# Q and K as two fp32r parts in one half of the array, and the last scatters set between the masks

## The chip, the core and the metric

One NeuronCore of a Trainium2 chip runs the whole layer in one launch. The time is that of the device, from the first instruction to the last, in microseconds (us). The engines are TensorE (PE, its weight loads are listed as PEld), VectorE (DVE), ScalarE (ACT), GpSimd (POOL) and SyncE (SP, which issues most DMAs).

## What is computed

A layer on x of 8 x 1024 tokens with 256 features: layer norm, causal attention with 16 heads of 16 features (softmax in fp32, a mask of -1e30), and beside it a mixture of 8 experts (top 2, 1024 slots each, 1024 hidden units). The three are added.

```python
qkv = x @ w_qkv                                   # 256 -> 3 x 256, 16 heads of 16
scores = einsum('...hqd,...hkd->...hqk', q, k) / sqrt(256)
scores = where(tri(1024), scores, -1e30)
out = einsum('...hqk,...hkd->...qhd', softmax(scores), v) @ w_o
logits = relu(x @ rw1 + rb1) @ rw2 + rb2          # router; top 2 of 8
disp = zeros((8, 1024, 256)).at[ids, pos].add(x)  # tokens to their expert's slots
eo = relu(disp @ ew1 + eb1) @ ew2 + eb2
x = x + out + (eo[ids, pos] * probs).sum(over the two)
```

## The kernel before, in words

**Phase 1** goes over 16 blocks of 512 tokens. Of each it makes the transpose, the router's hidden layer and logits, V, and the four 128-row tiles of Q and K transposed. `first` (ACT), `rest` (DVE), `second` (ACT) and `third` (POOL) cut Q and K into three bf16 parts, and SP stores them to DRAM (`qk_parts`). POOL scatters each block's tokens into `disp` with eight indirect DMAs (`scatter`, L679), whose addresses come from DVE's `weights` and `positions`.

**Phase 2** goes over 32 units (`u`), one for each batch entry and group of four heads. A unit has 12 steps of four heads, which gives 48 slots. In a slot PE makes two score products. `s2_chunk` (L1389) is keys by queries for this unit and goes through ACT's exp (L871) into `pt`. `s1_chunk` (L1291) is queries by keys for the next unit, and DVE takes its maximum over the keys (`reduce`, L1110 with the causal mask on diagonal tiles, L1113 without). The negated maximum enters the second product as two more rows of the stack. Exps that hold the causal edge are masked by POOL (`mask`, L697). `av_step` (L1410) multiplies the exps of a whole step with V, four heads side by side in four column strips of the array, once in four slots. The stacks `ks`, `qs` hold six products of bf16 parts one below the other: 6 x 16 = 96 rows, and 98 with the two rows of the maximum. SP loads them from `qk_parts` (`load_stack`, L463), two units ahead.

Each unit also has one piece of expert work, 256 tokens of an expert (H: first layer, S: second layer; T: transpose; L1257 and L1416) and in some units a piece of the output projection (W, L1257). All of it is cut into matmuls of 128 x 256 and spread over the slots by `plan`, which charges each slot for its own matmuls and fills it up. Unit 0 gets its pieces only from slot 33 on. The order of every engine is written out; semaphores join them. Score banks are two for each product (`bS1`, `bS2`), so a product waits for the reader of the bank two slots back.

## Time and profile before

| | us |
|---|---|
| median of three runs (1818.73 to 1820.6) | 1820.44 |
| the profiled execution | 1822.64 |
| its span in the trace | 1820.9 |

The granted TensorE clock of the profiled execution was 0.979 on average. The page gives busy time by engine, and 40 slices of the span. Phase 1 takes the first 440 us, phase 2 the rest. A busy PE is not one that streams all the time, since the ends of matmuls are modelled: the starts are what can be read closely. In a timeline the first number is the start and the second the duration.

### The profile page before, as it was taken

The page shows a single profiled execution, that of the slowest core. Times are in us where ns is not written, and L with a number is a line of the kernel's source. Part 1 is how long each engine was busy: PE and PEld are TensorE (multiplying, and loading weights), DVE is VectorE, ACT ScalarE, POOL GpSimd, SP SyncE. Part 2 cuts the span into 40 slices and gives each one's busy share as a digit, 9 for nine tenths or more (in the row PEclk, how much of TensorE's full clock was granted, in tenths as well). Part 3 has the DMA queues.
Part 4 walks back from the last instruction along what each step waited for, and adds up shares of the span by engine and source line. Part 5 has one row for each costly group of instructions (what it writes and reads, how often), then busy time and mean ns, then how long its engine had stood idle before and what let it go on. Part 6 is the DMA issues. An engine that isn't in the chain of part 4 may idle for free.

```text
span 1820.9 us, 35681 instructions
## 1 busy us (share of the span) xinstructions
PE 1723.1 (95%) x12065; PEld 1101.4 (60%) x12065; DVE 1383.9 (76%) x4047; ACT 1158.0 (64%) x2425; POOL 824.9 (45%) x822
## 2 busy tenths in 40 slices
PE   5995999997899999999999999999999999999996
PEld 3874777775355566556555655665565556555654
DVE  5663777776578888888888888788888888887871
ACT  3552545454566777677677767776777777677774
POOL 5452555556333444354344344543544443444443
PEclk9997999998799999999999999999999999999998
DMA  9568555544343445454645544453545445444512
GB/s 317 179 181 207 174 166 158 161 137 135 75 92 65 89 82 102 74 98 80 114 78 91 100 74 89 76 109 68 100 83 106 80 91 100 72 91 74 82 38 35
DMA packets 158598, 196.76 MB, mean 108 GB/s; under 512 B 26619, under 2 KB 133507, under 8 KB 158288
## 3 DMA queue, kind: packets, MB, share of 16 engines
q1 hardware_dynamic: 134192, 172.63, 41.7%
q0 software_dynamic: 24224, 21.85, 8.0%
q8 instruction: 96, 1.57, 0.4%
q14 instruction: 86, 0.70, 0.1%
HBM read 112.80 MB, written 93.91 MB: 114 GB/s over the span
## 4 chain that ended last, share of the span: by engine, by line
PE 61%; DVE 3%; ACT 3%; issue 2%; DMA 2%; SPq 1%; POOL 0%; DVEq 0%; ACTq 0%; POOLq 0%
PE bank L1257 19%; PE bank L1389 15%; PE bank L1410 14%; PE bank L1291 12%; DVE bank L1110 2%; DMA xd<-disp 1%; ACT pt L871 1%; ACT hf L890 1%; PE bank L1416 1%; SPq L463 1%; DVE eo L1224 1%; DMA attc<-att 1%; ACT w2h L796 1%; SPq L546 0%; PE bank L1468 0%
## 5 line engine op out<-in xcount | busy, mean ns | idle before, releaser
L871 ACT ACTIVATE pt<-bank 128x512 f32<-128x512 f32 (+3 forms) x1536 | 746.2, 493 | 403.0 <-PE bank L1389 376.1
L1110 DVE CUSTOM_DVE_ANT_0 bank<-bank,causal 128x128 f32<-128x128 f32 (+3 forms) x1024 | 502.3, 498 | 188.2 <-PE bank L1291 174.8
L1389 PE MATMUL bank<-qs,ks 98*128 98x512 bf16 (+3 forms) x1536 | 520.2, 339 | 12.5 <-ACT pt L871 7.8
L1291 PE MATMUL bank<-ks,qs 96*128 96x512 bf16 (+3 forms) x1536 | 504.5, 331 | 14.0 <-DVE mxA L1110 7.2
L1113 DVE TENSOR_REDUCE mxB<-bank 128x1 f32<-128x512 f32 x512 | 348.9, 688 | 48.3 <-PE bank L1291 41.1
L1410 PE MATMUL bank<-pt,vh 128*32 128x512 f32 (+3 forms) x3072 | 329.3, 501 | 10.2 <-POOL pt L697 10.2
L1389 PEld LDWEIGHTS bank<-qs,ks 98*128 98x128 bf16 x1536 | 148.9, 97 | 307.6 <-ACT pt L871 218.6
L697 POOL TENSOR_SCALAR_AFFINE_SELECT pt<-pt 128x512 f32<-128x512 f32 x256 | 168.9, 660 | 365.9 <-ACT pt L871 365.9
L719 POOL TENSOR_TENSOR hl<-hf,hh 128x512 fp32r<-128x512 f32 x128 | 163.6, 1278 | 134.3 <-ACT hh L914 134.3
L1291 PEld LDWEIGHTS bank<-ks,qs 96*128 96x128 bf16 x1536 | 150.4, 99 | 49.2 <-DVE mxA L1110 17.7
L1257 PE MATMUL bank<-w2h,hl 128*128 128x256 f32 x512 | 177.6, 347 | 0.0
L1257 PE MATMUL bank<-dTh,w1h 128*128 128x256 f32 x512 | 171.3, 335 | 0.5 <-ACT hf L890 0.4
L1257 PE MATMUL bank<-w2h,hh 128*128 128x256 f32 x512 | 168.7, 329 | 2.1 <-POOL hl L719 1.4
L1257 PE MATMUL bank<-w2l,hh 128*128 128x256 f32 x512 | 170.0, 332 | 0.0
L726 POOL DMA_INDIRECT out_dram<-eo,tok x64 | 101.6, 1587 | 122.7 <-issue 120.4
L1257 PE MATMUL bank<-dTh,w1l 128*128 128x256 f32 x512 | 156.7, 306 | 0.0
L1257 PE MATMUL bank<-dTl,w1h 128*128 128x256 f32 x512 | 155.4, 304 | 0.0
L1410 PEld LDWEIGHTS bank<-pt,vh 128*32 128x32 f32 x3072 | 60.6, 108 | 122.8 <-issue 76.7
L822 ACT ACTIVATE hT<-bank,biasT 128x512 f32<-128x512 f32 x128 | 84.8, 686 | 60.6 <-PE bank L1263 60.6
L838 ACT ACTIVATE qst<-bank 128x512 bf16<-128x512 f32 x64 | 37.9, 593 | 118.9 <-PE bank L1263 118.8
L1257 PEld LDWEIGHTS bank<-w2h,hh 128*128 128x128 f32 x512 | 97.9, 191 | 18.6 <-POOL hl L719 2.0
L1257 PEld LDWEIGHTS bank<-w2h,hl 128*128 128x128 f32 x512 | 98.2, 192 | 17.4
(156 smaller groups left out, 3172.4 us busy)
## 6 DMA issues: line engine op xcount, KB each, us to landing
qk_parts<-qst SPq DMA_DIRECT2D x64, 384.0 KB, 2.6
ks<-qk_parts SPq DMA_DIRECT2D x192, 128.0 KB, 4.4
qs<-qk_parts SPq DMA_DIRECT2D x192, 128.0 KB, 7.1
v_ones<-vst SPq DMA_DIRECT2D x64, 256.0 KB, 3.4
wstage<-in_L_ffn_ew_dram SPq DMA_DIRECT2D x16, 1024.0 KB, 8.9
vh<-v_ones SPq DMA_DIRECT2D x32, 512.0 KB, 3.7
disp<-fill SPq DMA_DIRECT2D x8, 1088.0 KB, 11.8
xd<-disp SPq DMA_DIRECT2D x32, 272.0 KB, 8.4
```

The lines of the kernel that those rows point to most:

```text
L697: nc.gpsimd.affine_select(out=pt[s % 2][:, :, 0:P], in_=pt[s % 2][:, :, 0:P], compare_op=ALU.is_ge, fill=0.0, base=0, pattern=[[0, HG], [1 ...
L719: nc.gpsimd.tensor_tensor(hl[:, 2 * r:2 * r + 2, :], hf[r % 2][:, :, :], hh[:, 2 * r:2 * r + 2, :].bitcast(F32), ALU.subtract).then_inc(h_ ...
L726: nc.gpsimd.indirect_dma_start(out=outf, out_offset=bass.IndirectOffsetOnAxis(ap=tok[u % 2][:, r:r + 1], axis=0), in_=eo[r][:, :], in_offs ...
L822: nc.scalar.activation(hT[:, m, :], ringG[(14 * p + m) % 4][:, :], ACT.Relu, bias=biasT[:, RB + m:RB + m + 1]).then_inc(g_act, 1)
L838: nc.scalar.activation(qst[k][:, 0, :], ringG[(14 * p + 10 + k) % 4][:, :], ACT.Copy).then_inc(b1_done, 1)
L871: nc.scalar.activation(pt[s % 2][:, j, 0:nq], bS2[j % 2][:, 0:nq], ACT.Exp, scale=RS).then_inc(exp_done, 1)
L1110: nc.vector.tensor_tensor_reduce(bank, bank, causal[:, 512 - nk:512], 1.0, LOWEST, ALU.add, ALU.max, accum_out=dst).then_inc(s1_max, 1)
L1113: nc.vector.tensor_reduce(dst, bank, AX, ALU.max).then_inc(s1_max, 1)
L1257: return mm(dst, a, b, start=(first and t == 0), stop=(last and t == 2))
L1291: o = mm(bank[:, 0:nk], qs[g][0:KR, qt // 4, j, P * (qt % 4):P * (qt % 4 + 1)], ks[g][0:KR, kc, j, 0:nk], start=True, stop=True)
L1389: o = mm(bank[:, 0:nq], ks[g][0:KR + MROWS, kt // 4, j, P * (kt % 4):P * (kt % 4 + 1)], qs[g][0:KR + MROWS, c, j, q0 - 512 * c:512], start ...
L1410: o = mm(bAV[c][32 * j:32 * j + 32, q0 - 512 * c:512], vh[g % 2][:, kt, j, :], pt[s % 2][:, j, 0:nq], start=(kt == 0), stop=True, tile_pos ...
```

## The change

Q and K are cut into two fp32r parts (`PARTS` 2), and three products of parts make the stack: 3 x 16 = 48 rows, 50 with the maximum. `second`, `third` and their tiles are gone; `rest` writes the second part itself. The stack of an even group lies in partitions 0 to 49, that of an odd group in 64 to 113, two groups in one tile. So the two score products of a slot, which belong to neighbouring groups, use different halves of the array (a tile of 64 rows by 128 columns each); in the first unit's maxima alone all 128 rows are used, with zeros in the others. The slots are written in pairs: four score products in a row, then the step of V, then all the filling of both slots. `STEP1` is put in another order, so that both products of a slot have the same width. At block 3 only group 0 is loaded, and group 1 at block 14, after the last early maximum. The last block's `weights` and `positions` go into slots 1 and 3 of unit 0, its eight scatters in twos behind the masks at slots 3, 7, 11 and 15, and the splitting of the first expert's weights to slots 12 to 24.

```diff
-PARTS = 3
-TERMS_Q = (0, 0, 0, 1, 1, 2)
-TERMS_K = (0, 1, 2, 0, 1, 0)
+PARTS = 2
+TERMS_Q = (0, 0, 1)
+TERMS_K = (0, 1, 0)
...
-        STEP1 = [(q, 0) for q in range(4)] + [(4, 0), (4, 1), (5, 0), (6, 0), (7, 1), (7, 0), (6, 1), (5, 1)]
+        STEP1 = [(q, 0) for q in (3, 2, 1, 0)] + [(q, 0) for q in (4, 5, 6, 7)] + [(q, 1) for q in (7, 6, 5, 4)]
...
-                own.append((n2 + n1 + 4 * av) / 256)
+                own.append(0.9 + (max(n2, n1) + 4 * av) / 256)
...
+        LAST_ROWS = (3, 7, 11, 15)
+        W1_HIGH = (12, 13, 14, 16)
+        W1_LOW = (18, 20, 22, 24)
...
-                    for g in range(2):
-                        load_stack(ks[g], 1, TERMS_K, 0, g, qk_ready[g])
-                        load_stack(qs[g], 0, TERMS_Q, 0, g, qk_ready[g])
+                    load_stack(ks[0], 1, TERMS_K, 0, 0, qk_ready[0])
+                    load_stack(qs[0], 0, TERMS_Q, 0, 0, qk_ready[0])
...
                 if n == NB - 2:
+                    sp.wait_ge(s1_max, APART + 2 + NS * HG)
+                    load_stack(ks[0], 1, TERMS_K, 0, 1, qk_ready[1])
+                    load_stack(qs[0], 0, TERMS_Q, 0, 1, qk_ready[1])
                     store_max(0, 0, 0)
...
-                for k in range(4):
-                    third(n, k)
...
+                    if u == 0 and slot in LAST_ROWS:
+                        if slot == LAST_ROWS[0]:
+                            pool.wait_ge(slot_ready, NB)
+                            settled()
+                        i = LAST_ROWS.index(slot)
+                        scatter(NB - 1, i // 2, range(2 * (i % 2), 2 * (i % 2) + 2))
...
+                lo = HALF * (g % 2)
+                rows = slice(lo, lo + KR + MROWS)
+                o = mm(bank[:, 0:nq], ks[g // 2][rows, kt // 4, j, P * (kt % 4):P * (kt % 4 + 1)],
...
-                for slot in range(NS * HG):
-                    s, j = slot // HG, slot % HG
+                for slot in range(0, NS * HG, 2):
+                    s = slot // HG
...
-                    s2_chunk(u, s, j, g)
-                    if u + 1 < U:
-                        s1_chunk(u + 1, s, j, g1, bS1)
+                    for j in (slot % HG, slot % HG + 1):
+                        s2_chunk(u, s, j, g)
+                        if u + 1 < U:
+                            s1_chunk(u + 1, s, j, g1, bS1)
...
-                    if j == 3 and s > 0:
+                    if slot % HG == 2 and s > 0:
                         av_step(u, s - 1, g)
```

On PE, at the start of unit 5, the instructions before are (`qs,ks` and `ks,qs` the two score products, `pt,vh` the product with V, `w1h`, `w1l` the filling):

```order
2842 L1389 MATMUL bank<-qs,ks 128x512
2843 L1291 MATMUL bank<-ks,qs 128x128
2844 L1257 MATMUL bank<-dTh,w1h 128x256
2845 L1257 MATMUL bank<-dTl,w1h 128x256
2846 L1257 MATMUL bank<-dTh,w1l 128x256
2847 L1257 MATMUL bank<-dTh,w1h 128x256
2848 L1389 MATMUL bank<-qs,ks 128x512
2849 L1291 MATMUL bank<-ks,qs 128x128
2850 L1410 MATMUL bank<-pt,vh 32x128 x4
2851 L1468 MATMUL bank<-ident,mxBr 16x128
2852 L1257 MATMUL bank<-dTl,w1h 128x256
```

The same place on PE now:

```order
2835 L1384 MATMUL bank<-qs,ks 128x512
2836 L1284 MATMUL bank<-ks,qs 128x512
2837 L1384 MATMUL bank<-qs,ks 128x512
2838 L1284 MATMUL bank<-ks,qs 128x512
2839 L1405 MATMUL bank<-pt,vh 32x128 x4
2840 L1248 MATMUL bank<-dTh,w1h 128x256
2841 L1248 MATMUL bank<-dTl,w1h 128x256
2842 L1248 MATMUL bank<-dTh,w1l 128x256
2843 L1463 MATMUL bank<-ident,mxBr 16x128
```

The four score products now stand in a row with equal widths, and the filling of both slots stands behind the product with V, where a score product had followed it.

On POOL, between the last blocks and the first masks of unit 0, before (L672 is `third`, L691 splits expert weights, L679 scatters, L697 masks):

```order
73 L672 TENSOR_TENSOR qst<-res,qst 128x512 x4
74 L691 TENSOR_TENSOR w1l<-wstage,w1h 128x512 x4
75 L679 DMA disp<-fill,slot 8192x272 x8
76 L697 AFFINE_SELECT pt<-pt 128x4x128 x5
77 L691 TENSOR_TENSOR w2l<-wstage,w2h 128x512 x3
```

And on POOL now:

```order
59 L697 AFFINE_SELECT pt<-pt 128x4x128
60 L679 DMA disp<-fill,slot 8192x272 x2
61 L697 AFFINE_SELECT pt<-pt 128x4x128
62 L679 DMA disp<-fill,slot 8192x272 x2
63 L697 AFFINE_SELECT pt<-pt 128x4x128
64 L679 DMA disp<-fill,slot 8192x272 x2
65 L697 AFFINE_SELECT pt<-pt 128x4x128
66 L679 DMA disp<-fill,slot 8192x272 x2
67 L691 TENSOR_TENSOR w1l<-wstage,w1h 128x512 x4
```

The first mask no longer stands behind twelve other instructions, and the last three of the first four have two scatters ahead of each.

## Rows read from the trace of the kernel before

**Rows 1.** The page, part 1: busy time, share, instructions.

```profile
PE 1723.1 (95%) x12065; PEld 1101.4 (60%) x12065; DVE 1383.9 (76%) x4047; ACT 1158.0 (64%) x2425; POOL 824.9 (45%) x822
```

**Rows 2.** Busy time by stretch: length, PE, PEld, DVE, ACT, POOL, clock, DMA share, GB/s.

```profile
142.00:166.00 24.00, 1.86 (x9) 1.39 (x8) 3.14 (x11) 0.60 (x1) 2.98 (x3) 0.61 1.05 261
...
441.00:471.00 30.00, 13.59 (x67) 3.99 (x71) 15.13 (x53) 9.97 (x23) 17.07 (x18) 0.55 0.63 130
```

**Rows 3.** Busy time by stretch, in phase 2.

```profile
1000.00:1200.00 200.00, 197.65 (x1482) 119.31 (x1481) 166.19 (x488) 142.03 (x313) 88.31 (x87) 1.00 0.50 87
```

**Rows 4.** One line's instructions: L1468, one a unit; first and last start.

```profile
L1468 PE MATMUL bank<-ident,mxBr x32: 273/278/278, 443.4 to 1766.9; 128*16 128x128 f32 x32
```

**Rows 5.** Timeline of PE in unit 12: start, duration, instruction.

```profile
1003.37 0.28 PE L1257 MATMUL bank<-w2h,hh 128*128 128x256 f32 x1
1003.49 0.28 PE L1257 MATMUL bank<-w2l,hh 128*128 128x256 f32 x1
1003.61 0.34 PE L1389 MATMUL bank<-qs,ks 98*128 98x384 bf16 x1
1003.79 0.38 PE L1291 MATMUL bank<-ks,qs 96*128 96x512 bf16 x1
1004.10 1.07 PE L1410 MATMUL bank<-pt,vh 128*32 128x512 f32 x8
1005.10 0.28 PE L1389 MATMUL bank<-qs,ks 98*128 98x256 bf16 x1
```

**Rows 6.** Timeline of PE a few slots later, where the next unit begins.

```profile
1010.78 0.39 PE L1389 MATMUL bank<-qs,ks 98*128 98x512 bf16 x1
1011.00 0.22 PE L1291 MATMUL bank<-ks,qs 96*128 96x128 bf16 x1
1011.03 0.36 PE L1257 MATMUL bank<-dTh,w1h 128*128 128x256 f32 x1
1011.23 0.28 PE L1257 MATMUL bank<-dTl,w1h 128*128 128x256 f32 x1
...
1011.81 0.22 PE L1291 MATMUL bank<-ks,qs 96*128 96x128 bf16 x1
1011.96 0.43 PE L1410 MATMUL bank<-pt,vh 128*32 128x128 f32 x8
1012.32 0.28 PE L1468 MATMUL bank<-ident,mxBr 128*16 128x128 f32 x1
```

**Rows 7.** Timeline of PE in phase 1: column strips, then fp32r products of 512 columns.

```profile
116.23 1.47 PE L1353 MATMUL bank<-hT,rw2p 128*32 128x512 f32 x12
117.63 0.50 PE L1261 MATMUL bank<-xTh,wqh 128*128 128x512 f32 x1
117.97 0.40 PE L1262 MATMUL bank<-xTl,wqh 128*128 128x512 f32 x1
118.20 0.39 PE L1263 MATMUL bank<-xTh,wql 128*128 128x512 f32 x1
```

**Rows 8.** Timeline of PE's weight loads at the same place.

```profile
117.63 0.19 PEld L1261 LDWEIGHTS bank<-xTh,wqh 128*128 128x128 f32 x1 [0.84 <-issue]
117.74 0.19 PEld L1262 LDWEIGHTS bank<-xTl,wqh 128*128 128x128 f32 x1
```

**Rows 9.** Timeline of the DMA issues of SP around 136 us, and of DVE.

```profile
136.10 3.05 SPq L463 DMA_DIRECT2D ks<-qk_parts  x6
...
143.38 0.49 SPq L444 DMA_DIRECT2D xb<-in_L_attn_x_dram  x1
...
162.19 1.40 DVE L984 BATCH_NORM_STATS2 stats<-xb 128x6 f32<-128x256 f32 x4 [23.71 <-DMA xb<-in_L_attn_x_dram]
```

**Rows 10.** Timelines of POOL and of PE where phase 2 begins.

```profile
446.25 4.95 POOL L691 TENSOR_TENSOR w1l<-wstage,w1h 128x512 fp32r<-128x512 f32 x4
451.36 0.99 POOL L679 DMA_INDIRECT disp<-fill,slot  x1 [0.16 <-issue]
...
460.33 0.97 POOL L679 DMA_INDIRECT disp<-fill,slot  x1 [0.30 <-issue]
...
462.02 1.94 PE L1410 MATMUL bank<-pt,vh 128*32 128x512 f32 x8 [9.57 <-POOL pt L697]
```

More of the change, by code:

```diff
@@ L89, in layer_kernel @@
         RB = 8 * MH
-        qs = [sb(f"qs{i}", [P, 2, HG, 512], BF16) for i in range(2)]
-        ks = [sb(f"ks{i}", [P, 2, HG, 512], BF16) for i in range(4)]
+        HALF = P // 2
+        qs = [sb("qs0", [P, 2, HG, 512], F32R)]
+        ks = [sb(f"ks{i}", [P, 2, HG, 512], F32R) for i in range(2)]
         wstage = sb("wstage", [P, 2048])
@@ L96, in layer_kernel @@
         mxBr = sb("mxBr", [P, HG * 4])
-        mparts = [sb(f"mparts{i}", [16, MROWS, P], BF16) for i in range(2)]
+        mparts = [sb(f"mparts{i}", [16, MROWS, P], F32R) for i in range(2)]
         banks = [ctx.enter_context(nc.psum_tensor(f"bank{i}", [P, 512], F32)) for i in range(8)]
@@ L118, in layer_kernel @@
         vst = sb("vst", [P, TB, NH, 32], F32, p1)
-        qst = [sb(f"qst{i}", [P, PARTS, BLK], BF16, p1) for i in range(4)]
-        res = [sb(f"res{i}", [P, BLK], F32, p1) for i in range(4)]
+        qst = [sb(f"qst{i}", [P, PARTS, BLK], F32R, p1) for i in range(4)]
         fill = sb("fill", [P, 8, ROW], F32, p1)
@@ L659, in _ @@
             nc.gpsimd.tensor_tensor(wol[:, :, :], wos[:, :, :], woh[:, :, :].bitcast(F32), ALU.subtract)
-            for i in range(4):
-                o = nc.gpsimd.memset(ks[i][:, :, :, :].bitcast(F32), ONES2)
+            nc.gpsimd.memset(qs[0][:, :, :, :].bitcast(F32), 0.0)
+            for i in range(2):
+                o = nc.gpsimd.memset(ks[i][:, :, :, :].bitcast(F32), 1.0)
             o.then_inc(k_ones, 1)
@@ L667, in settled, with scatter @@
                 pool.sem_inc(pool_passed, 1)
-            def third(n, k):
-                pool.wait_ge(b2_done, 4 * n + k + 1)
-                nc.gpsimd.tensor_tensor(qst[k][:, 2, :], res[k][:, :], qst[k][:, 1, :],
-                                        ALU.subtract).then_inc(split_done, 1)
-            def scatter(n, k):
+            def scatter(n, k, tiles):
                 p = n % PB
-                for t in range(TB):
+                for t in tiles:
                     nc.gpsimd.indirect_dma_start(
@@ L743, in _ @@
                     inverse_deviation(n + 2)
[L744 to L752 removed]
+                if n < NB - 1:
+                    pool.wait_ge(slot_ready, n + 1)
+                    settled()
+                    for k in range(2):
+                        scatter(n, k, range(TB))
             pool.wait_ge(added, 16)
@@ L839, in first @@
                                              ).then_inc(b1_done, 1)
[L841 to L852 removed]
+                    for k in range(4):
+                        first(k)
                     act.wait_ge(gap_ready, n + 1)
                     nc.scalar.activation(one["egap"][:, :], one["gap"][:, :], ACT.Exp).then_inc(e_done, 1)
[L855 to L860 removed]
             act.sem_inc(exp_done, 2)
@@ L929, in _ @@
                         high_w(b + 1, w, w1_ld, w1_hi, w1h)
-                    w2_at = 32 if u == 0 else 4
+                    if u == 0 and slot in W1_HIGH:
+                        high_w(0, W1_HIGH.index(slot), w1_ld, w1_hi, w1h)
+                    w2_at = 36 if u == 0 else 4
                     if g == 0 and 0 <= slot - w2_at < 4:
@@ L1163, in _ @@
             rest(NB - 1, 3)
-            weights(NB - 1)
-            positions(NB - 1)
             def attend(u, g, c, stage):
@@ L1234, in _ @@
                         reduce(u + 1, slot // HG, slot % HG, (u + 1) % 2, bS1)
+                    if u == 0 and slot == 1:
+                        weights(NB - 1)
+                    if u == 0 and slot == 3:
+                        positions(NB - 1)
                     for k in after(u, slot, "PTSM", 1):
```

82 lines of the change are left out of this document (30 added, 52 removed).

## The prediction

> **What bounds the kernel now.** I read the page's busy shares first: PE is busy 95% of the span, DVE 76%, ACT 64% [rows 1]. The table by stretches says where that holds: in phase 2 PE is busy 197.65 of 200 us at full clock, DVE 166.19, ACT 142.03 [rows 3]. Outside that stretch there are two holes. In one of 24 us from 142 us on, PE does 1.86 us of work at a DMA share above one; in one of 30 us from 441 us on it does 13.59 us, at a clock of 0.55 [rows 2]. The first unit's tail and the last unit matter little. So three things are to be priced: a unit of phase 2, and the two holes.
>
> A unit lasts (1766.9 - 1012.32) / 18 = 41.9 us: L1468 stands once at each unit's start, the last at 1766.9 and unit 13's at 1012.32 [rows 4, 6]. DVE works 0.83 of it, 34.8 us, and ACT 0.71, 29.7 us [rows 3]. Those two are the floors if PE became free.
>
> PE's own sum for a unit comes from the distances between starts, since the ends are modelled. A score product of 512 columns takes 0.22 to 0.23 us, of 384 0.18, of 256 0.12, a filling matmul of 256 columns 0.12 [rows 5, 6]; for 128 columns I take 0.07, from the same scale. Each of the two products comes 24 times with 512 columns and 8 times each with 384, 256 and 128: 2 x (24 x 0.227 + 8 x (0.174 + 0.120 + 0.067)) = 16.7 us. The product with V takes 1.00 us at 512 columns and 0.36 at 128 until the next score product starts, 0.78 and 0.58 between by the same slope, 9.4 us in its twelve steps; and the score product ahead of it takes 0.15 us for 128 columns in place of 0.07, so entering costs 0.09, 1.1 us in twelve [rows 5, 6]. The filling is 108 matmuls on average (96 for the expert, 12 for the output projection), 13.0 us, and 0.6 us of transposes. One thing more: behind a 128-column score product the second filling matmul starts 0.23 us after that product (1011.23 against 1011.00), not 0.19 [rows 6], some 0.3 us a unit. Sum 41.1 us against 41.9 measured. The other 0.8 us are waits. PE streams nearly without a gap, and what the change does to PE's sum it does to the time.
>
> **Part 1, the pairing of score products.** Both products of a slot have the same width now and lie in different halves. If they stream together, a slot costs its width once. I take the fp32r rate from the filling, which is fp32r and takes 0.12 us for 256 columns like bf16 [rows 5]: no loss from the type. A weight load is another matter. In bf16 it hides behind 0.07 us. In fp32r it doesn't, by the 0.04 us above, so it lasts some 0.11 us and a 128-column slot costs 0.11. Slots: 24 x 0.231 + 8 x (0.178 + 0.124 + 0.112) = 8.8 us, with 4 ns for the second start. Saving on this term: 16.7 - 8.8 = 7.9 us a unit.
>
> **Part 2, what the halves cost.** The array changes its tiling twice for each pair, from whole to halves and back. No row of before shows that for halves, but column strips do. Leaving strips for a bf16 score product costs 1005.10 - 1004.10 = 1.00 us for a group that streams four passes of 0.213; entering costs 0.09, and the two passes take little besides, so leaving costs 0.10 [rows 5, 6]. Leaving them for fp32r costs more: I give L1261 the same 0.10 us, and then L1262 stands 0.34 us behind it in place of the 0.23 from L1262 to L1263 [rows 7]. The weight load of L1261 begins only when the strips are done, at 117.63, while that of L1262 runs early [rows 8]. So a change of tiling ahead of an fp32r load costs 0.10 + 0.11 = 0.21 us, and 0.10 ahead of a small one. Bounds: zero if halves need no change, 0.21 if they behave as strips do. I take 0.21, as it is the only row with the same type and load. A unit has about 23.5 entries into halves at 0.21 (4.8 us), 11.5 exits straight to filling at 0.21 (2.4 us), twelve entries to V at 0.09 (1.1 us), and twelve exits from V, which now go to fp32r filling in place of a bf16 product, at 0.21 (2.5 us).
>
> PE's sum after: 8.8 + 4.8 + 2.4 + 1.1 + 2.5 + V without its exits 8.3 + filling and transposes 13.6 = 41.5 us. With the same 0.8 us of waits that is 42.3, 0.4 us **more** than now. DVE's floor of 34.8 lies well below, so DVE and ACT hide their bursts of two. Over the 30 units from 1 to 30: +12 us. Unit 31 has no first products, thus no pairing, and still the changes; ACT's chain covers part of it: +4 us (0 to +6).
>
> The Trainium skill (TensorEngine Tiling (Array Packing), Key Properties) says that changing the tiling mode, not just the tile, drains the engine, and counts 64 x 128 as a mode of its own. The rows show it for strips; for halves it rests on the page alone.
>
> **Part 3, phase 1.** `second` and `third` leave ACT and POOL, which aren't the bound there: free. `qk_parts` grows from 6 to 8 bytes a value, hidden under PE except in the hole. At 136 us SP still issues stacks of group 1, so block 6's x is issued at 143.38, and DVE waits 23.71 us for it while the DMA engines are full [rows 2, 9]. Twelve of 24 stack loads and half their bytes go away, 1.5 MB. SP is free some 9 us earlier, and 1.5 MB read and written at the 261 GB/s of that stretch are 11.5 us. I take -10 us (-5 to -15). The same 1.5 MB return at block 14, where nobody waits before unit 0: free.
>
> **Part 4, the start of phase 2.** Now PE waits for the first mask until 462.02: POOL first splits four weight tiles (4.95 us) and issues eight scatters (451.36 to 461.3) [rows 10]. Afterwards the mask goes first. But DVE's last `weights` and `positions`, about 8 us, still stand between early maxima, and each of the next three masks has two scatters of 1.3 us ahead, so POOL needs 3.2 us a step and 13 us for four. I count the hole from 20 us of wait to about 10: -10 us (-4 to -16). Late next are the weights of the second layer, whose load waits for the split that moved to slots 18 to 24.
>
> **Sum.** 1822.6 (profiled) - 10 - 10 + 12 + 4 = 1818.6 for such an execution; the median of the runs lies 2.2 us lower, so 1816.4. The last digits mean nothing here; I say **1815 us**, with its own range 1780 to 1850 (0.02 us more or less on 60 changes in 31 units is 37 us).
>
> **Rivals.**
> *Changing to halves is cheap.* If the loads hide and only the 0.10 remains, 47 loads of 0.11 go, 5.2 us: PE's sum is 36.3, and with DVE at 34.8 the unit will lose some 1.3 us in mutual waits, 37.6. That is -4.3 x 30 = -129 against now, in all 1822.6 - 20 - 129 - 2 = 1671. If there is no drain either, PE needs 33 us, DVE is the bound, a unit lasts 36.3 and the time is 1632. For it: strips share rows with nothing, halves are another direction of the array, and no row shows them. Against it: rows 7 and 8. The Trainium skill (TensorE: Matmul & The Clock Gate, The mechanism) has a rule for it: weight loads are pulled ahead of running matmuls when their row groups don't conflict. Chance 0.36.
> *The halves load one after the other.* Then a pair needs four loads in a row, 0.44 us, before its last product streams. By the loads of 0.11 a pair of 512 columns takes 0.10 more, of 384 0.16, narrower ones 0.22: 12 x 0.10 + 4 x 0.16 + 8 x 0.22 = 3.6 us a unit, **slower**, 1815 + 108 = 1923. It decides from where two loads outlast one stream, below 512 columns. For it: no row shows two 128-column loads at once. Against it: the strips' loads overlap. Chance 0.13.
> *The products don't stream together.* The saving of 7.9 us falls away: 1815 + 31 x 7.6 = 2050. Against it: four strips stream together, x8 in 1.07 us [rows 5]. Chance 0.07.
> *The holes stay as they are*, by a late x or a late second-layer weight, with units as forecast: 1835. Chance 0.04.
>
> **Chances.** Forecast 0.40, of which faster by over 0.2% 0.21, within 0.2% 0.05, slower 0.14. With the cheap change (0.36, faster) and the slower cases (0.24): faster 0.57, same 0.05, slower 0.38. The 0.2% is about what a measurement of this kernel can tell from no change. The range 1625 to 1870 leaves out the two dear cases.
>
> **What will show it.** In the timeline of PE: the second product of a slot starting within 0.02 us of the first (together), and the first of a pair 0.2 us late behind filling (change of tiling and load) or not. The distance of L1463 from unit to unit: 42 us by the forecast, 37 to 38 by the cheap change, 46 by serial loads. Around 142 us the wait for x should fall to some 12 us, and around 450 us PE's first V product should start near 452. I am wrong if a pair of 512-column slots with its changes costs other than 0.46 + 0.42 us.

## The result and the profile after

| | before, us | after, us |
|---|---|---|
| median of four runs each | 1820.52 (1818.73 to 1822.17) | 2211.61 (2195.13 to 2215.6) |
| the profiled execution | 1822.64 | 2214.73 |
| its span | 1820.9 | 2213.0 |
| mean granted TensorE clock | 0.979 | 0.857 |

The ratio is 1.213, 95% interval [1.208, 1.218]. The change costs 391 us where I forecast a gain of 5. Where two runs of one kernel lie more than 1.5% apart, the faster one, which has the higher clock, is the one compared.

The page, part 1, and the row of part 2 with PE's granted clock in tenths:

```profile
PE 2034.7 (92%) x12065; PEld 1281.2 (58%) x12065; DVE 1281.4 (58%) x4047; ACT 1082.9 (49%) x2361; POOL 751.9 (34%) x757
...
PEclk9999999969789888989888888887888888979976
```

Beside [rows 1], DVE and ACT do less work in all, and PE is busy 312 us more with as many instructions. A high busy share says little here: the clock is between 6 and 9 tenths through all of phase 2.

Busy time by stretch, for the stretches of [rows 2, 3] and for the last unit (columns as there):

```profile
142.00:166.00 24.00, 13.72 (x69) 10.95 (x66) 10.29 (x42) 3.87 (x7) 1.04 (x1) 0.79 0.82 288
...
441.00:471.00 30.00, 28.36 (x121) 11.17 (x117) 18.82 (x48) 15.25 (x33) 12.44 (x13) 0.50 0.61 110
1000.00:1200.00 200.00, 185.36 (x1142) 110.04 (x1141) 126.84 (x376) 109.73 (x249) 67.16 (x66) 0.87 0.46 75
2127.00:2213.00 86.00, 70.97 (x291) 41.59 (x287) 8.25 (x18) 28.60 (x64) 20.60 (x20) 0.60 0.16 22
```

One line's instructions, L1463 (L1468 in [rows 4]), one a unit:

```profile
L1463 PE MATMUL bank<-ident,mxBr x32: 270/415/415, 431.5 to 2127.7; 128*16 128x128 f32 x32
```

**Where the time went.** I cut the span at the starts of this line: 431.5, 501.3 and 2127.7 us for units 0, 1 and 31 as against 443.4, 512.7 and 1766.9. Phase 1 got 11.9 us shorter. Unit 0 lasts 69.8 us in place of 69.3. The thirty units between last 1626.4 us in place of 1254.2, 54.2 each in place of 41.8. From the last start to the end it is 85.3 us in place of 54.0. That is -11.9 + 0.5 + 372.2 + 31.3 = 392.1, the whole difference of the spans. So nearly all of it is 12.4 us a unit, thirty times.

**A pair at full clock is as forecast.** The timeline of PE, then of its weight loads, at a pair of 512 columns:

```profile
1453.22 0.50 PE L1384 MATMUL bank<-qs,ks 50*128 50x512 f32 x1
1453.22 0.73 PE L1284 MATMUL bank<-ks,qs 48*128 48x512 f32 x2
1453.56 0.39 PE L1384 MATMUL bank<-qs,ks 50*128 50x512 f32 x1
1453.88 0.38 PE L1248 MATMUL bank<-dTh,w1h 128*128 128x256 f32 x1
1454.11 0.28 PE L1248 MATMUL bank<-dTl,w1h 128*128 128x256 f32 x1
...
1454.58 0.28 PE L1248 MATMUL bank<-dTh,w1l 128*128 128x256 f32 x1
1454.79 0.49 PE L1384 MATMUL bank<-qs,ks 50*128 50x512 f32 x1
```

```profile
1453.22 0.18 PEld L1384 LDWEIGHTS bank<-qs,ks 50*128 50x128 f32 x1
1453.22 0.18 PEld L1284 LDWEIGHTS bank<-ks,qs 48*128 48x128 f32 x1
1453.33 0.19 PEld L1384 LDWEIGHTS bank<-qs,ks 50*128 50x128 f32 x1
...
1453.88 0.19 PEld L1248 LDWEIGHTS bank<-dTh,w1h 128*128 128x128 f32 x1 [0.37 <-issue]
```

The two products of a slot start together, and so do their loads. From the first product to the second slot it is 0.34 us, from there to the filling 0.32, to the next filling 0.23, and 0.21 from the last filling into the next pair. These are 1.10 us with two filling products of 0.12 in them: a pair with its changes costs 0.86 us, where I had 0.46 + 0.42 = 0.88. The 0.34 is the distance that [rows 7] show from L1261 to L1262, the first two fp32r products behind column strips: 0.23 and one load of 0.11 that isn't hidden. The same 0.11 comes once more behind the first filling product.

**The clock is not.** Busy time in steps of 4 us, through the end of one unit (the next begins at 1487.5) and around the wait for xd in it:

```profile
1477.00:1481.00 4.00, 4.00 (x28) 1.98 (x29) 2.44 (x11) 2.19 (x6) 0.63 (x1) 1.00 0.00 0
1481.00:1485.00 4.00, 3.42 (x27) 1.46 (x19) 2.68 (x15) 1.00 (x4) 1.82 (x3) 0.78 0.00 0
1485.00:1489.00 4.00, 4.00 (x23) 2.65 (x23) 1.41 (x4) 1.08 (x2) 1.03 (x2) 0.50 0.02 0
1489.00:1493.00 4.00, 4.00 (x18) 2.72 (x15) 2.73 (x9) 2.11 (x5) 0.63 (x1) 0.50 0.02 4
1493.00:1497.00 4.00, 4.00 (x31) 2.78 (x30) 2.68 (x10) 3.04 (x8) 1.45 (x2) 0.94 0.42 135
...
1509.00:1513.00 4.00, 2.45 (x18) 0.99 (x16) 2.83 (x5) 1.61 (x4) 1.89 (x2) 1.00 0.99 121
1513.00:1517.00 4.00, 0.96 (x4) 0.72 (x4) 0.24 (x2) 0.00 (x0) 2.83 (x2) 0.62 0.58 78
1517.00:1521.00 4.00, 4.00 (x14) 2.36 (x13) 2.89 (x5) 2.66 (x6) 1.29 (x1) 0.50 0.04 8
```

The granted clock falls from 1.00 (2.4 GHz) to 0.50 (1.2 GHz) in two places of a unit. One is behind the narrow slots at its end. The timeline of PE there:

```profile
1481.63 0.38 PE L1248 MATMUL bank<-w2h,hl 128*128 128x256 f32 x1
1481.94 0.32 PE L1384 MATMUL bank<-qs,ks 50*128 50x128 f32 x1
1481.94 0.32 PE L1284 MATMUL bank<-ks,qs 48*128 48x128 f32 x1
...
1482.69 0.33 PE L1384 MATMUL bank<-qs,ks 50*128 50x128 f32 x1 [0.31 <-ACT pt L859]
1483.29 0.47 PE L1284 MATMUL bank<-ks,qs 48*128 48x128 f32 x1 [0.27 <-DVE mxB L1099]
1483.29 0.47 PE L1384 MATMUL bank<-qs,ks 50*128 50x128 f32 x1
```

In the 1.35 us from 1481.94 to 1483.29 PE starts five products of 128 columns, and it waits 0.31 us for ACT and 0.27 us for DVE to give banks back. The other place is behind a wait for the transfer of xd: of 8 us from 1509 on PE is busy 3.41. In the kernel before the clock is 1.00 on average from 500 to 1700 us.

The table of waits of PE from 600 to 2000 us (total, times, longest), and the page's chain by engine:

```profile
PE bank L1411 <- DMA xd<-disp: 49.5, 19, 6.0
PE bank L1405 <- POOL pt L697: 36.4, 22, 4.0
PE bank L1384 <- ACT pt L859: 7.3, 25, 0.3
...
PE 61%; DMA 20%; SPq 5%; issue 5%; DVE 4%; POOL 3%; ACT 2%; POOLq 0%; DVEq 0%; ACTq 0%
```

In the kernel before, DMA has 2% of the chain and SPq 1%, and PE waits 0.7 us for xd from 600 to 1760. The transfer of xd is issued behind the loads of both stacks on SP in both kernels. Two things about it are new: its transposes stand in slots 20 to 31 of a unit in place of 27 to 36, and it lands 13.5 us after its issue in place of 8.4 (medians), with the stacks ahead of it landing late too (11.8 in place of 7.1 for `qs`, with as many bytes). The waits themselves are small against 12.4 us a unit. What they do to the clock has to be tried.

### The profile page after: what moved, and what is told of

Same layout as the page of the kernel before. It is cut to its first block, busy times and chain, and to the rows that moved or that the text cites. A ratio compares the mean times of both kernels' runs of the same rounds, so it can differ in the third digit from the quotient of the medians.

```text
span 2213.0 us, 35309 instructions
## 1 busy us (share of the span) xinstructions
PE 2034.7 (92%) x12065; PEld 1281.2 (58%) x12065; DVE 1281.4 (58%) x4047; ACT 1082.9 (49%) x2361; POOL 751.9 (34%) x757
## 4 chain that ended last, share of the span: by engine, by line
PE 61%; DMA 20%; SPq 5%; issue 5%; DVE 4%; POOL 3%; ACT 2%; POOLq 0%; DVEq 0%; ACTq 0%
PE bank L1248 18%; DMA xd<-disp 14%; PE bank L1384 13%; PE bank L1405 10%; PE bank L1252 4%; DMA out_dram<-wob 4%; PE bank L1254 4%; PE bank L1253 4%; PE bank L1284 3%; SPq L465 3%; SPq L552 2%; DMA xb<-in_L_attn_x_dram 2%; POOL pt L697 1%; PE bank L1346 1%; PE bank L1411 1%
## 5 line engine op out<-in xcount | busy, mean ns | idle before, releaser
L859 ACT ACTIVATE pt<-bank 128x512 f32<-128x512 f32 (+3 forms) x1536 | 692.7, 491 | 775.4 <-PE bank L1384 772.4
L1099 DVE CUSTOM_DVE_ANT_0 bank<-bank,causal 128x512 f32<-128x512 f32 (+3 forms) x1024 | 488.1, 506 | 425.3 <-PE bank L1284 422.9
L1284 PE MATMUL bank<-ks,qs 48*128 48x512 f32 (+4 forms) x1536 | 599.7, 455 | 11.1 <-DVE mxB L1099 6.2
L1384 PE MATMUL bank<-qs,ks 50*128 50x512 f32 (+3 forms) x1536 | 577.1, 452 | 15.2 <-ACT pt L859 9.7
L1405 PE MATMUL bank<-pt,vh 128*32 128x512 f32 (+3 forms) x3072 | 376.7, 567 | 39.7 <-POOL pt L697 39.4
L697 POOL TENSOR_SCALAR_AFFINE_SELECT pt<-pt 128x512 f32<-128x512 f32 x256 | 184.1, 719 | 597.7 <-ACT pt L859 596.5
L1384 PEld LDWEIGHTS bank<-qs,ks 50*128 50x128 f32 x1536 | 276.5, 212 | 166.5 <-issue 60.9
L1284 PEld LDWEIGHTS bank<-ks,qs 48*128 48x128 f32 (+1 forms) x1536 | 281.5, 208 | 56.1 <-DVE mxB L1099 30.4
L1248 PEld LDWEIGHTS bank<-w2l,hh 128*128 128x128 f32 x512 | 106.9, 209 | 108.2 <-issue 107.8
L1248 PEld LDWEIGHTS bank<-dTh,w1h 128*128 128x128 f32 x512 | 125.6, 245 | 63.1 <-issue 55.1
L1248 PEld LDWEIGHTS bank<-dTh,w1l 128*128 128x128 f32 x512 | 125.7, 246 | 39.7 <-issue 39.5
## 6 DMA issues: line engine op xcount, KB each, us to landing
qs<-qk_parts SPq DMA_DIRECT2D x96, 256.0 KB, 11.8
wstage<-in_L_ffn_ew_dram SPq DMA_DIRECT2D x16, 1024.0 KB, 11.8
disp<-fill SPq DMA_DIRECT2D x8, 1088.0 KB, 11.8
xd<-disp SPq DMA_DIRECT2D x32, 272.0 KB, 13.5
```

What stands on the lines that cost most here:

```text
L697: nc.gpsimd.affine_select(out=pt[s % 2][:, :, 0:P], in_=pt[s % 2][:, :, 0:P], compare_op=ALU.is_ge, fill=0.0, base=0, pattern=[[0, HG], [1 ...
L859: nc.scalar.activation(pt[s % 2][:, j, 0:nq], bS2[j % 2][:, 0:nq], ACT.Exp, scale=RS).then_inc(exp_done, 1)
L1099: nc.vector.tensor_tensor_reduce(bank, bank, causal[:, 512 - nk:512], 1.0, LOWEST, ALU.add, ALU.max, accum_out=dst).then_inc(s1_max, 1)
L1248: return mm(dst, a, b, start=(first and t == 0), stop=(last and t == 2))
L1284: o = mm(bank[:, 0:nk], qs[g // 2][rows, qt // 4, j, P * (qt % 4):P * (qt % 4 + 1)], ks[g // 2][rows, kc, j, 0:nk], start=True, stop=True)
L1384: o = mm(bank[:, 0:nq], ks[g // 2][rows, kt // 4, j, P * (kt % 4):P * (kt % 4 + 1)], qs[g // 2][rows, c, j, q0 - 512 * c:512], start=True, ...
```

## Experiments

**Theory**, read from these rows: the tiling costs what I forecast, but PE has thinner stretches and more waits, and behind each the granted clock falls to half. **Rivals**: the changes of tiling cost more than the one pair shows; the loss is in bursts of two slots alone; it is in the fp32r loads. All "unit" figures below are the mean distance from unit 1's start to unit 31's; before 41.8, after 54.2. Experiments 2 to 6, 8 and 9 start from the kernel of the first, 7 and 10 to 12 from the kernel before.

**1. The load of xd first.** SP issues `load_disp(u + 1)` right behind V's load, ahead of `pack` and of the stacks.

```diff
@@ SP, per unit
+                if 0 < u < U - 1:
+                    s, v = f_end(chunk_use(u))
+                    sp.wait_ge(s, v)
+                    load_disp(u + 1, (u + 1) % 2)
                 if u:
                     pack(u - 1, 1)
```

> The changed kernel, with SP's load of the next chunk of expert rows (xd) issued ahead of the stacks of Q and K and of the move of the attention rows, right behind the load of V. In the changed kernel the load lands 13.5 us after its issue (8.4 before), the transposes of it stand earlier, and PE waits for it for 6 us or so in most units, after which the clock stands at half for 10 to 20 us. Clock theory (idle time and thin stretches take TensorE's clock down, and half clock is the larger part of the loss): the wait goes (2 us a unit) and one of two falls of the clock in a unit with it (4 to 5 us a unit), 2212 falls to 2000 to 2050 us, mean clock from 0.857 to above 0.91. Rival, dear halves (the changes of tiling and the loads in them are the loss): only the wait goes, 2150 us or more, the clock hardly moves.

Measured 2137.56 us, ratio 1.174 [1.163, 1.185], unit 51.8, clock 0.864. The wait for xd is gone from PE's table of waits, and 74 us with it; issued first, xd lands in 3.9 us. The clock hardly rose, so my 2000 to 2050 missed, and the time lies near the rival's 2150: this wait was not what kept the clock low.

**2. More work in the thin slots.** 21 useless fp32r products of 256 columns a unit, three ahead of slots 0, 36, 38, 40, 42, 44 and 46.

```diff
+                if 4 * s + j in (36, 38, 40, 42, 44, 46, 0) and u + 1 < U:
+                    for _ in range(3):
+                        mm(bank[:, 0:C], woh[:, 0, 0:P], woh[:, 0, :], start=True, stop=True)
```

> e1 with 21 useless fp32r matmuls of 256 columns a unit, three ahead of the score products of slots 0, 36, 38, 40, 42, 44 and 46, into the score bank that the product then overwrites. They add 21 x 0.12 = 2.5 us of streaming to each unit. Clock theory: the clock falls at a unit's end because these slots have narrow products, little filling and as many pauses for tiling as the wide ones; more work there holds it, some 10 us at half clock a unit become 5, so the kernel gets FASTER than e1 by 2 to 3 us a unit, 60 to 90 us in all, mean clock above 0.97. Rivals (direct cost of halves, waits): slower than e1 by 2.5 x 31 = 77 us.

Measured 2048.19 us, ratio 1.125 [1.112, 1.137], unit 48.7, clock 0.961: **89 us faster with 2.5 us more work in a unit**. The stretch from 1000 to 1200 us of the first experiment, and of this one:

```profile
1000.00:1200.00 200.00, 192.07 (x1149) 111.98 (x1147) 124.00 (x387) 106.59 (x246) 70.63 (x70) 0.83 0.41 70
```

```profile
1000.00:1200.00 200.00, 192.67 (x1371) 117.68 (x1369) 136.16 (x420) 118.36 (x275) 77.31 (x77) 1.00 0.49 80
```

PE is busy for the same time in both; only the clock differs, and how much comes through. No rival gives this sign. The useless products also give DVE and ACT time, but that is little: between the starts of units 1 and 31 PE is idle for 61.3 us in the first experiment and for 57.8 in this one. The clock is large enough: its mean over these units goes from 0.86 to 0.98. If all work at half clock took twice its time, that would be worth up to some 190 us (an estimate from the two clocks and spans), and the units lose 92 us with 75 us of work added.

**3. Whole array, constants.** Both score products over all 128 rows of a constant fp32r tile, one after the other; the scores are left out.

```diff
-                rows = slice(lo, lo + KR + MROWS)
-                o = mm(bank[:, 0:nq], ks[g // 2][rows, kt // 4, j, P * (kt % 4):P * (kt % 4 + 1)],
+                rows = slice(0, P)
+                o = mm(bank[:, 0:nq], woh[rows, 0, 0:P], ...
```

> e1 with both score products taken over all 128 rows of the array, so no half and no change of tiling there; for that they multiply a constant tile (w_o's high part) by itself, same type fp32r, same column counts, same order, same waits, loads and bursts. The scores are left out thus. By the rows of before PE's sum for a unit is 16.7 for the products + 0.7 for loads behind narrow ones + 1.1 + 2.5 for entering and leaving V + 8.3 V + 13.6 filling = 42.9 us, with 0.8 us of waits 43.7, total 1850 to 1880 us. Clock theory: the clock stays above 0.97, as there are no pauses around the score products, and this is FASTER than e1 by over 100 us although PE streams 7.9 us more in each unit. Rival, planner or waits (the bursts of two and the thin slots do it without any tiling): the clock falls here too, 1950 us or more.

Measured 1971.09 us, ratio 1.082 [1.075, 1.090], unit 47.2, clock 0.986. Streaming each product by itself beats streaming both together by 166 us. The clock theory's sign and clock came true, its 1850 to 1880 did not: the time fits the rival's 1950 or more. PE waits 24.1 us for POOL's masks and 20.3 for DVE's maxima from 600 to 1900 us, against 0.6 and 7.1 in the kernel before. So there is a loss that has nothing to do with halves; these waits are under 2 us of the 3.5 that a unit takes over my 43.7, and the rest isn't shown.

**4. Halves, bf16 constants.** As the first, with a constant bf16 tile as both operands; the scores are left out.

```diff
-                o = mm(bank[:, 0:nq], ks[g // 2][rows, ...], qs[g // 2][rows, ...], ...)
+                o = mm(bank[:, 0:nq], cz[rows, 0:P], cz[rows, 0:nq], start=True, stop=True)
```

> e1 with the products in halves as in the change, but on a constant bf16 tile: the scores are left out. The loads of weights then take 0.025 us in place of 0.11. If the exposed fp32r loads are what makes the halves dear, PE's sum falls from 41.5 to 38.7 us a unit (0.11 less on 23.5 entries). Clock theory: less time for loads is still a pause for each change, so the clock falls as in e1 or more, and the time is within 60 us of e1 less 2.6 x 31 = 80, 1900 to 1980 us. Rival, loads alone: 1740 us with the clock above 0.95. The second slot of a pair should start 0.23 us after the first, not 0.335.

Measured 2027.17 us, ratio 1.113 [1.105, 1.121], unit 48.4, clock 0.90. The second slot of a pair now stands 0.22 us behind the first in place of 0.33. The gain is 110 us, less than either forecast, and the clock is still low.

**5. Single slots in halves.** The first experiment's kernel with slots one by one.

```diff
-                for slot in range(0, NS * HG, 2):
+                for slot in range(NS * HG):
-                    if slot % HG == 2 and s > 0:
+                    if j == 3 and s > 0:
```

> The kernel of the first experiment (load of xd first), but with the slots one by one: two score products, the V step once in four slots, the filling of this slot, as in the kernel before. The halves are entered and left once a slot in place of once a pair. Theory A (each change of tiling ahead of an fp32r load costs PE 0.21 us, whatever stands around it): about 20 more pairs of changes a unit at some 0.42 us, less the burst waits of pairs (1 to 2 us a unit): +6.5 to +8 us a unit over 52.05, so 58.5 to 60 and 2340 to 2380 us in all. Theory B (the loss is mostly from the bursts of two slots, which make DVE, POOL and PE wait for each other): single slots gain, unit below 51, 2100 us or less. Theory C (thin stretches with changes drop the clock): on top of A the narrow slots have as many changes per product as they can, mean clock below the 0.864 of the first experiment, and over 2380 us.

Measured 2099.53 us in the profiled execution, with unit 49.7 and clock 0.935; the other run took 2157.14 at 0.903. With one run to compare there is no interval. It isn't shown to be slower than pairs, though the array changes its tiling twice as often: theory A's 2340 missed by 240, C's lower clock didn't come, and B's forecast (unit below 51, 2100 us or less) was met. The timeline of PE shows why the price of tiling is right all the same:

```profile
1198.41 0.49 PE L1385 MATMUL bank<-qs,ks 50*128 50x512 f32 x1
1198.41 0.50 PE L1285 MATMUL bank<-ks,qs 48*128 48x512 f32 x1
1198.84 0.39 PE L1249 MATMUL bank<-w2h,hh 128*128 128x256 f32 x1
1199.07 0.28 PE L1249 MATMUL bank<-w2l,hh 128*128 128x256 f32 x1
1199.18 0.29 PE L1249 MATMUL bank<-w2h,hl 128*128 128x256 f32 x1
1199.40 0.49 PE L1385 MATMUL bank<-qs,ks 50*128 50x512 f32 x1
```

From 1198.41 to 1199.40 PE streams 0.213 us of scores and three times 0.12 of filling; the other 0.42 is the way into the halves and out again. 36 slots pay that and twelve pay 0.12 more than before ahead of V, about 16 us a unit, against the 8.2 or so that streaming together saves: 41.1 + 16 - 8.2 is 48.9, and waits and a clock a little under full are left for the rest of the 49.7. A single slot takes 0.43 us to its filling and a pair 0.34 + 0.32, so the second slot of a pair adds 0.23, the stream of its width: its load is hidden. PE's waits for ACT, POOL and DVE are 14 us in 1300, and from 1000 to 1600 us the clock is 0.97 to 0.99. Pairs halve the price of tiling, and lose as much by waits and clock: between the starts of units 1 and 31 PE is idle for 61.3 us in the first experiment and for 15.8 here, and the clock there is 0.86 and 0.96. So the number of changes of tiling alone doesn't set the clock. The clock does fall in its last unit, to 0.55.

**6. Filling spread to the narrow slots.** The planner charges each slot 2.2 and each V step 1.8 more, so filling moves from wide slots to narrow ones; the work is the same.

```diff
-                own.append(0.9 + (max(n2, n1) + 4 * av) / 256)
+                own.append(2.2 + (max(n2, n1) + 4 * av) / 256 + (1.8 if av else 0))
```

> The kernel of the first experiment (load of xd first), with the planner charging what the trace of the changed kernel shows: a slot of the pair costs its width once, and 2.2 units of 256 columns for its changes of tiling, a V step 1.8 more, so that more filling falls to the narrow slots 36 to 47 and less to the wide ones. No work is added or removed. Theory A (PE's clock falls in the stretch of narrow slots with little filling): the clock rises towards the 0.961 that useless products there gave, and without those products' 2.5 us of work: unit 46.5 to 49.5 us, 1975 to 2070 us. Theory B (where the filling stands is indifferent, the loss is in the changes and waits): 2137 us within 25, clock about 0.864.

Measured 2085.91 us, ratio 1.145 [1.141, 1.150], unit 50.7, clock 0.907. It lies between the two forecasts: the same work in another place is 52 us faster and the clock rises, but the bursts still wait for their readers (PE is idle for 69 us between the starts of units 1 and 31). Almost half of the gain stands in the last unit, which falls from 87.9 to 62.8 us as its clock rises from 0.56 to 0.89. It supports the clock theory in sign, and in size for that unit alone.

**7. The kernel before, in pairs.** Only the order: four products, V, the filling of both slots.

```diff
-                for slot in range(NS * HG):
-                    s, j = slot // HG, slot % HG
+                for slot in range(0, NS * HG, 2):
+                    s = slot // HG
```

> The kernel before, with one edit: slots in pairs, so that four score products stand in a row, then the V step, then the filling of both slots. bf16 stacks over 98 rows of the whole array, nothing else changed: no halves, no fp32r loads, no late scatters. It measures what the order in pairs costs by itself. The prediction's step (DVE and ACT hide their bursts of two): 1820 within 10 us. Rival (bursts of two with only two banks a product make PE wait for DVE's maxima and ACT's exps, 1.5 to 2.5 us a unit, as the third experiment's waits suggest): 1865 to 1900 us. Clock at 0.97 or above by both.

Measured 1887.38 us, ratio 1.036 [1.033, 1.040], unit 44.0, clock 0.982. PE's waits in this kernel from 600 to 1800 us, then in the kernel before from 600 to 1760:

```profile
PE bank L1389 <- ACT pt L871: 17.2, 51, 0.7
```

```profile
PE bank L1389 <- ACT pt L871: 5.5, 8, 0.7
```

The order in pairs costs 2.2 us a unit at full clock. That isn't all bursts. Behind V there is now fp32r filling where a bf16 product stood, and the second filling product starts 0.22 to 0.23 us behind the first in place of 0.12. V takes 1.00 us to what follows, as before. The timeline of PE behind a step of V:

```profile
1200.73 0.39 PE L1257 MATMUL bank<-w2h,hl 128*128 128x256 f32 x1
1200.96 0.28 PE L1257 MATMUL bank<-w2h,hh 128*128 128x256 f32 x1
```

Twelve such exits are 1.2 to 1.3 us a unit, a price that my part 2 held. About 1 us is left for the bursts: the banks are two for each product, a burst of two slots needs both back at once, and ACT and DVE don't hide it. The table of waits has 0.4 us a unit of that.

**8. Whole array, bf16 constants.** The third experiment's kernel with the bf16 tile; the scores are left out.

```diff
-                o = mm(bank[:, 0:nq], woh[rows, 0, 0:P], ...
+                o = mm(bank[:, 0:nq], cz[rows, 0:P], cz[rows, 0:nq], start=True, stop=True)
```

> Completes a square of four: the third experiment's kernel (pairs, both products over the whole array of 128 rows) with the constant operand in bf16 in place of fp32r; the scores are left out, so its output is not the layer's. fp32r in halves 2137, bf16 in halves 2027, fp32r over the whole array 1971. If the two losses simply add (halves -166 us from fp32r to fp32r, type -110 us from halves to halves), it gives 1861 us, unit 43.8. If the type costs nothing where the halves aren't used (a load of 0.11 us hides behind a stream of 0.22): 1960. If the order in pairs costs nothing beside halves and type: 1820 to 1835.

Measured 1946.89 us, ratio 1.069 [1.066, 1.072], unit 46.5, clock 0.98. The losses don't add: bf16 gains 24 us over the whole array and 110 us in halves. That is as the prices above have it: a load of 0.11 us stands open behind each change of tiling, and the halves bring some 24 more such changes ahead of a score product, 2.6 us a unit or 80 us in all (an estimate). The rest of the 110 would be clock. It stands 60 us above the seventh, which has the same pairs, type and array. What is left between them is the new `STEP1`, the planner's charge (0.9 a slot, one width), the load of xd, the starts and the constants; no run takes these apart. PE's table of waits has 34.6 us for POOL's masks, 4.1 at the longest, and no such row in the seventh:

```profile
PE bank L1405 <- POOL pt L700: 34.6, 26, 4.1
```

Equal widths put both 128-column products of a slot together, and those slots then hold little else to cover a mask; that this is the reason was not tried.

**9. Single slots in halves, bf16 constants.** The fifth with the constant bf16 tile; the scores are left out. Its edit is that of the fourth.

> The kernel with single slots in halves, with both operands of the score products from a constant bf16 tile; the scores are left out, so its output is not the layer's. It splits the price of going into the halves and back, 0.41 us a slot there, into what the fp32r load takes and what stays. Theory A (the 0.41 holds one load of 0.11 us at the entry or behind the last product that a short bf16 load lets go, as the bf16 pairs show with 0.307 us from the last product to the filling in place of 0.428): unit 49.3 - 36 x 0.12 = 45.0 us, clock 0.97 or more, 1955 to 1985 us. Rival B (the price is the change of tiling, whatever is loaded): unit 49, 2090 to 2130 us. Rival C (loads are the whole price): unit 42 or less, 1860 us.

Measured 2012.18 us, ratio 1.105 [1.101, 1.110], unit 47.6, clock 0.912. From a slot's last product to the filling it is 0.32 us in place of 0.43: one load of 0.11, as expected. It goes in all 48 slots, those ahead of V too (0.32 in place of 0.43): 5.3 us. But the unit shortens by 2.2, and the time missed theory A's 1955 to 1985. Between the starts of units 1 and 31 PE is idle for 53.5 us in place of 15.8, 1.3 us a unit, and the clock falls from 0.96 to 0.92. A PE with less to do loses part of the gain again.

**10 to 12. The two other parts alone, on the kernel before.** Late scatters, weights and splits; then late stacks of group 1; then both.

```diff
@@ late scatters, on POOL (DVE's weights, positions into slots 1 and 3)
+                    if u == 0 and slot in LAST_ROWS:
+                        ...
+                        scatter(NB - 1, i // 2, range(2 * (i % 2), 2 * (i % 2) + 2))
@@ late stacks, on SP
-                    for g in range(2):
-                        load_stack(ks[g], 1, TERMS_K, 0, g, qk_ready[g])
-                        load_stack(qs[g], 0, TERMS_Q, 0, g, qk_ready[g])
+                    load_stack(ks[0], 1, TERMS_K, 0, 0, qk_ready[0])
+                    load_stack(qs[0], 0, TERMS_Q, 0, 0, qk_ready[0])
...
+                    load_stack(ks[1], 1, TERMS_K, 0, 1, qk_ready[1])
+                    load_stack(qs[1], 0, TERMS_Q, 0, 1, qk_ready[1])
```

> The kernel before with one part of the change alone: the last block's weights, positions and scatters, and the splitting of the first expert's weights, moved amid the slots of unit 0. Q and K stay three bf16 parts. Theory A (the prediction's part 4): PE's wait for the first mask shrinks, unit 1 starts some 10 us earlier, 1811 us. Theory B (read from the changed kernel: its first V product came 10.8 us earlier than its phase 1 explains, but units 0 to 1 then lasted 69.8 us as against 69.3, since PE ran at half clock until 471 us and the second layer's weights were late): given back, 1821 within 3 us. Rival C (weights that stand later in unit 0 make the splits of the second layer later still): 1825 us or more.

> The kernel before with another part alone: at block 3 SP loads only group 0's stacks, and group 1's at block 14. Theory A (the prediction's part 3: twelve loads and their bytes leave the hole at 142 us, and come back where nobody waits): -8 to -12 us, 1809 to 1813 us, with x of block 6 issued near 134 in place of 143.38. Rival B (bf16 stacks of three parts are as many bytes at block 14, where they now hold up the maxima ahead of unit 0): the gain is given back, 1821 within 3 us, or slower.

> The kernel before with both parts, late scatters and late stacks, and still bf16 stacks over the whole array with single slots: what the change would be without its halves and pairs. If the two add by the prediction's steps: -20 us, 1801. If the late scatters are given back and the late stacks are not, 1809 to 1813 us. The changed kernel started unit 0 at 431.5 us as against 443.4, which this should show too.

Measured, with the kernel before at 1824.88 us in seven runs beside them: late scatters 1815.8 us, ratio 0.995 [0.993, 0.997]; late stacks 1814.9, 0.994 [0.992, 0.996]; both **1806.46 us, 0.990 [0.988, 0.991]**. Each interval lies below 1, so each of the three beats the kernel before, by 1% or less; both together are the fastest of all. My reading of the changed kernel, that the late scatters are given back, falls: they gain 9 us alone. In the version with both, unit 0 begins at 434.1 us and unit 1 at 495.8, 9.3 and 16.9 us earlier than before. Its rows for the two holes:

```profile
142.00:166.00 24.00, 11.74 (x43) 9.47 (x42) 9.13 (x29) 4.34 (x8) 5.59 (x6) 0.72 0.75 242
441.00:471.00 30.00, 25.91 (x141) 8.10 (x140) 23.76 (x59) 17.44 (x36) 15.38 (x17) 0.87 0.64 136
```

**The ladder.** Each step differs from the next by what is named; the steps include what they do to the clock, and another order would share the sum otherwise. Before 1821; slots in pairs 1887 (+66, of which some 37 are the exits from V to fp32r filling); new widths, charge, start and constants 1947 (+60, with some 10 us gained at the start in it); halves 2027 (+80); fp32r and the real stacks 2138 (+110); xd behind the stacks 2212 (+74).

## Why the prediction was wrong

It was wrong in sign and size, and the range, up to 1870, missed by 340 us.

**What bounds the kernel: right for the kernel before.** In the changed one PE has 61% of the chain as before, but DMA has 20% in place of 2%: PE's sum no longer gives the time alone.

**Part 1, products stream together: right.** They start within 0.01 us, and their loads too. The rivals of serial loads and of products one after the other are out, and so is the cheap change, the rival to which I gave most (0.36).

**Part 2, the price of changing the tiling: right for one pair, and the step behind it wrong.** I had 0.88 us for a pair of 512 columns, and it is 0.86. (Added again, 23.5 entries at 0.21 are 4.9 us and the slots 8.9, which makes the sum 41.6 or 41.7 in place of 41.5; that is 5 us in all.) The distances to L1463 were to be 42 and are 54. The working failed where it says "with the same 0.8 us of waits" and "DVE and ACT hide their bursts of two". That step read hiding off the mean busy shares, 34.8 and 29.7 us of 41.9. But a burst of four products meets two banks each, whatever the mean; the seventh experiment leaves about 1 us a unit for that, and in the changed kernel's surroundings the waits came to 3.2 in place of 0.8, as worked out below. Nor did I price the new `STEP1` and charge, which I read as giving equal widths only. And I took the clock as held at 1.00 through any of it, though [rows 2] had shown me 0.55 in a stretch of waits.

A unit by terms, from the forecast to the changed kernel: 42.3; PE's own sum 1.5 more (in pairs that a late bank splits, the second product of a slot starts up to 0.24 us behind the first); waits 2.4 more, for banks and for masks (distances more than 0.25 us above the median of their kind come to 3.2 us a unit in the second experiment, V's passes apart); half clock 5.6 (51.8 of the first against 48.7 - 2.5 of the second); the load of xd 2.4 (54.2 - 51.8). These are 54.2. The terms of 1.5 and 2.4 are read from the second experiment, whose clock is nearly full; the 5.6 holds all that its useless products mend, and the 3.5 us less of PE's idle time in 30 units say that few waits are in it.

**xd was not looked at.** I costed stacks only in phase 1. In phase 2 the load of xd stands behind both stacks on SP, as it did, what it serves is planned five to nine slots earlier by the new charge, and it lands 5 us later behind fp32r stacks of as many bytes. It is 74 us by the first experiment. Following the reader of each transfer, and not only the queue, would have found the first half of it.

**Unit 31: mis-sized.** +4 became +31. PE runs at a clock of 0.60 there, against 0.89 over the last unit before:

```profile
1767.00:1821.00 54.00, 39.41 (x287) 26.17 (x284) 9.28 (x18) 28.95 (x65) 22.08 (x21) 0.89 0.27 35
```

Each slot has one score product there, all in the same half, so each pair still pays its way in and out and streams nothing beside. Over the whole array (the third experiment) the last unit takes 59.6 us at 0.88.

**Part 3: right.** Forecast -10 us, measured -11.9 to unit 0; x of block 6 is issued at 132.88 in place of 143.38, and the wait for it is 11.85 us, where I had 12:

```profile
132.88 0.43 SPq L445 DMA_DIRECT2D xb<-in_L_attn_x_dram  x1
...
151.34 1.41 DVE L974 BATCH_NORM_STATS2 stats<-xb 128x6 f32<-128x256 f32 x4 [11.85 <-DMA xb<-in_L_attn_x_dram]
```

**Part 4: right alone, lost in company.** The first V product came at 439.3 us, 22.7 earlier than before: 11.9 of that is phase 1 and 10.8 the hole, where I had 10. (The 452 us I named left out my own 10 of phase 1.) The scatters stand between the masks as forecast, two at a time, with 3.1 us from the mask at 440.63 to that at 443.72 where I had 3.2. The first mask, the first product with V and the split that follows the scatters:

```profile
433.89 0.64 POOL L697 TENSOR_SCALAR_AFFINE_SELECT pt<-pt 128x512 f32<-128x512 f32 x1 [10.19 <-ACT pt L859]
...
439.29 1.08 PE L1405 MATMUL bank<-pt,vh 128*32 128x512 f32 x4
...
450.97 3.75 POOL L691 TENSOR_TENSOR w1l<-wstage,w1h 128x512 fp32r<-128x512 f32 x3
```

But from 441 to 471 us PE runs at 0.50 with 28.36 of 30 us busy, where the same edit with bf16 stacks and single slots has 0.87 with 25.91. Unit 0 lasts 69.8 us there and 61.7 here. So the edit gains 9 us in one kernel and gives its gain back in the other. That stretch in the third experiment (pairs, whole array) and in the fifth (single slots, halves):

```profile
441.00:471.00 30.00, 27.34 (x149) 14.43 (x142) 22.31 (x56) 17.74 (x37) 15.26 (x16) 0.96 0.65 114
441.00:471.00 30.00, 28.36 (x117) 11.17 (x117) 18.29 (x44) 14.67 (x32) 13.01 (x14) 0.50 0.62 111
```

It is the halves that do it, and not the pairs: in halves the clock of this stretch is 0.50 to 0.59 and unit 0 lasts 65.1 to 76.6 us in every experiment, over the whole array in pairs it is 0.96 and 0.94, with 63.2 and 63.1 us (experiments 3 and 8, both on constants).

**Rivals.** Slower was to come from serial loads or serial products. It came by a way I hadn't listed, thin work that loses the clock, which turns a cost of 7 us a unit into one of 12.

The Trainium skill (TensorEngine Tiling (Array Packing), Key Properties) says that a change of mode drains the engine. The rows agree for halves too: 0.42 us for the way in and out with fp32r, 0.30 with a bf16 load (the ninth experiment).

## What to carry to other kernels

Before pricing a faster step on TensorE, ask what the stretch around it will look like: where it gets thin or waits for a bank, the granted clock can halve and take back more than was saved (5.6 us a unit here), and a busy share of 92% shows none of it. Price a burst by the number of buffers its readers have to give back, not by the mean load of their engines, and look at what type follows each change of tiling once the order is new. Mixing array tilings pays only if one way in and out (0.42 us with fp32r here) is spread over clearly more than 0.42 us of streaming saved; two slots of 512 columns save 0.45.

## What the runs showed that I had not expected

- Added useless work made the program 89 us faster, by a clock of 0.961 in place of 0.864.
- In halves, a second fp32r slot starts 0.34 us behind the first, though the stream takes 0.213; with bf16 it starts 0.22 us behind. The 0.11 between belongs to the change of tiling ahead of the first slot: a single slot has it too, 0.43 us to the filling with fp32r and 0.32 with bf16.
- Stacks of as many bytes, loaded as fp32r in half as many transfers, land in 11.8 us in place of 7.1, and what is issued behind them in 13.5 in place of 8.4; issued first, it lands in 3.9.
- Twice as many changes of tiling made the program no slower (2099.5 against 2137.6 us) and raised the clock from 0.864 to 0.935.
